# Four of sixteen weight merges rewritten as plain signs and multiply-adds

## The diff under test

For steps 9, 11, 13 and 15 of each pair, ScalarE makes one pass over both sequences (1024 columns) that turns the mask into 2 x mask - 1, with immediate scale and bias. VectorE then makes two multiply-adds of 512 columns, one for each sequence: sign times `coeff` (a scalar per partition, read through a pointer) plus W. The other twelve steps stay at two ScalarE passes of 512 columns and one VectorE addition of 1024. The plain steps also leave out the `mask_seen` increment.

```diff
@@ -229,6 +229,7 @@
         TABLES = 3 + 2 * E
+        PLAIN = (9, 11, 13, 15)
@@ -430,6 +431,10 @@
             def to_sign(q, s):
 
+                if s in PLAIN:
+                    act.wait_ge(mask_ok[s], 16 * (q + 1))
+                    nc.scalar.activation(slot(s, False), slot(s), ACT.Copy, scale=2.0, bias=-1.0).then_inc(sign_ok, 1)
+                    return
                 act.wait_ge(mask_ok[s], 16 * (q + 1)).then_inc(mask_seen, 1)
                 for b in range(2):
                     ins = nc.scalar.activation(slot(s, False)[:, b, :], slot(s)[:, b, :], ACT.Identity,
@@ -622,6 +627,14 @@
                 h, k = part_of(s)
                 if isinstance(q, int) and q == 0:
                     dve.wait_ge(q_diag, k + 1)
+                if s in PLAIN:
+                    for b in range(2):
+                        ins = nc.vector.scalar_tensor_tensor(
+                            out=slot(s, False)[:, b, :], in0=slot(s, False)[:, b, :],
+                            scalar=coeff_sb[:, bass.ds(2 * q + b, 1)],
+                            in1=q_raw[:, k, HALF * h:HALF * h + HALF], op0=ALU.mult, op1=ALU.add)
+                    ins.then_inc(w_ok, 1)
+                    return
                 wide = q_raw[:, k, HALF * h:HALF * h + HALF].unsqueeze(1).to_broadcast([P, 2, HALF])
                 nc.vector.tensor_tensor(slot(s, False), slot(s, False), wide, ALU.add).then_inc(w_ok, 1)
```

## The computation

```python
def _L3_cond_ref(hidden_states, W, b, coeff, mask):
    output = jnp.einsum('bsi,oi->bso', hidden_states, W) + b
    sign = (2 * mask - 1).astype(hidden_states.dtype)
    diff = jnp.einsum('bsi,bio->bso', hidden_states, sign)
    return output + diff * coeff[:, None, None]

x = x + _L0_cond_ref(x, itok_B_0_2, ...)     # linear + low-rank, per sequence
x = x + _L1_cond_ref(x, ..., itok_B_0_15)    # 64x64 matrix along the tokens, per sequence
x = x + _L2_cond_ref(x, itok_B_0_7, ...)     # linear + gated low-rank experts
x = x + _L3_cond_ref(x, L3_cond_W, L3_cond_b, condB_coeff, mask)
```

## Where the time went without the edit

| | |
|---|---|
| median of 3 runs | 642.84 us |
| profiled execution, its own time | 641.93 us |
| profiled execution, span of the core | 640.1 us |
| granted TensorE clock, mean | 1.00 |
| TensorE (PE) busy | 631.5 us, 99% |
| VectorE (DVE) busy | 450.4 us, 70% |
| ScalarE (ACT) busy | 468.6 us, 73% |
| DMA | 266 GB/s, mean over the span |

### Its profile

One profiled execution on the slowest core, in us unless ns is written; L12 is line 12 of the kernel. 1 busy time (PEld: TensorE's weight loads), 2 busy tenths in 40 slices (PEclk: granted clock), 3 DMA queues, 4 the chain that ended last, 5 costly groups with the idle time before them and its releaser, 6 DMA issues.

```text
span 640.1 us, 13073 instructions
## 1 busy us (share of the span) xinstructions
PE 631.5 (99%) x4222; PEld 437.5 (68%) x4222; DVE 450.4 (70%) x699; ACT 468.6 (73%) x740; POOL 13.6 (2%) x25
## 2 busy tenths in 40 slices
PE   8999999998999999999999999999999999999997
PEld 7999999863757575757474747474747474748473
DVE  5722212389978787878787878787878787878774
ACT  5422113489888888888879797979797979797973
POOL 3200000200000000000000000000000000000000
PEclk9999999999999999999999999999999999999999
DMA  8511050999697969796979797979797979797950
GB/s 329 159 63 37 33 188 21 337 372 384 234 342 263 355 251 346 258 355 253 347 260 350 257 343 265 343 265 331 277 341 267 336 273 332 276 328 280 338 220 33
DMA packets 89521, 170.26 MB, mean 266 GB/s; under 512 B 9763, under 2 KB 14755, under 8 KB 89507
## 3 DMA queue, kind: packets, MB, share of 16 engines
q1 hardware_dynamic: 89218, 169.69, 75.1%
q10 hardware_dynamic: 288, 0.40, 0.3%
HBM read 161.67 MB, written 8.39 MB: 266 GB/s over the span
## 4 chain that ended last, share of the span: by engine, by line
PE 96%; ACT 2%; DMA 1%; issue 1%; DVE 0%; ACTq 0%; POOL 0%; POOLq 0%
PE d L897 32%; PE c L859 26%; PE r L779 8%; PE r L836 8%; PE c L779 5%; PE c L873 3%; PE r L823 3%; PE d L779 3%; PE turn_ps L881 3%; ACT w_right L435 2%; PE c L871 1%; PE r L868 1%; DMA m_raw<-in_w 1%; PE c L897 1%; PE c L806 0%
## 5 line engine op out<-in xcount | busy, mean ns | idle before, releaser
L435 ACT ACTIVATE w_right<-mask_right,minus_c,twice_c 128x512 f32<-128x512 int32 x256 | 188.1, 804 | 0.0
L435 ACT ACTIVATE w_left<-mask_left,minus_c,twice_c 128x512 f32<-128x512 int32 x256 | 185.6, 803 | 0.1
L626 DVE TENSOR_TENSOR w_right<-w_right,q_raw 128x1024 f32<-128x1024 f32 x128 | 154.1, 1223 | 36.8 <-ACT w_right L435 36.7
L859 PE MATMUL c<-pv_hi,yt 128*128 128x448 f32 (+1 forms) x512 | 163.9, 386 | 0.0
L626 DVE TENSOR_TENSOR w_left<-w_left,q_raw 128x1024 f32<-128x1024 f32 x128 | 154.7, 1221 | 7.3 <-ACT w_left L435 6.4
L897 PE MATMUL d<-w_right,x3t 128*64 128x512 f32 (+1 forms) x512 | 112.7, 587 | 3.1 <-DVE w_right L626 3.1
L897 PE MATMUL d<-w_left,x3t 128*64 128x512 f32 (+1 forms) x512 | 115.2, 592 | 0.0
L859 PEld LDWEIGHTS c<-pv_hi,yt 128*128 128x128 f32 x512 | 96.2, 188 | 17.3
L859 PE MATMUL c<-pv_lo,yt 128*128 128x512 f32 (+1 forms) x256 | 97.3, 380 | 0.0
L897 PEld LDWEIGHTS d<-w_right,x3t 128*64 128x64 f32 x512 | 36.0, 137 | 77.1 <-issue 54.4
L897 PEld LDWEIGHTS d<-w_left,x3t 128*64 128x64 f32 x512 | 33.9, 136 | 57.5 <-issue 47.5
(11 more groups left out here) (112 smaller groups left out, 687.5 us busy)
## 6 DMA issues: line engine op xcount, KB each, us to landing
mask_left<-in_mask SPq DMA_DIRECT2D x128, 512.0 KB, 6.8
mask_right<-in_mask SPq DMA_DIRECT2D x128, 512.0 KB, 8.7
x_in<-in_x SPq DMA_DIRECT2D x16, 512.0 KB, 6.3
out_x<-out_sb SPq DMA_DIRECT2D x31, 256.0 KB, 4.8
a_raw<-in_labelers SPq DMA_DIRECT2D x32, 128.0 KB, 4.2
q_raw<-in_w3t SPq DMA_DIRECT2D x8, 512.0 KB, 5.2
m_raw<-in_m2ext SPq DMA_DIRECT2D x7, 580.0 KB, 9.4
m_raw<-in_w SPq DMA_DIRECT2D x6, 512.0 KB, 3.2
```

Of the source, the lines that this page charges most:

```text
L435: ins = nc.scalar.activation(slot(s, False)[:, b, :], slot(s)[:, b, :], ACT.Identity, scale=twice_c[:, bass.ds(2 * q + b, 1)], bias=minus_ ...
L626: nc.vector.tensor_tensor(slot(s, False), slot(s, False), wide, ALU.add).then_inc(w_ok, 1)
L859: ins = mm(c_ps[h][:, 0:n_cols], yt[:, k, a, :], b[:, k, cols], start=(k == 0 and n == 0), stop=False)
```

## A guess before measuring

The prediction took TensorE to bound the kernel nearly everywhere, waiting only 3.1 us for merged weights. Gains of 1.1 us in pair 0 and 0.6 in the last pair summed to 1.7, giving 641.2 us, range 640.2 to 642.6.

## On the chip

Run time stayed within half a per cent, down by 0.36%.

With the change the kernel takes 640.25 us (median of 6 runs, 639.88 to 641.32), against 642.76 us for the kernel before over 6 runs on the same chip (641.81 to 643.12). The ratio is 0.9964, with a 95% interval of 0.9954 to 0.9974: faster by about 0.36%, or 1.7 to 3.0 us. The profiled execution took 641.32 us with a span of 639.5 us.

The account below looks back on a forecast made before the run.

Parts of the forecast that it names:

- Nothing in the middle pairs: Fourteen middle pairs: a shorter ScalarE pass gains nothing; VectorE takes on less than 1 us per pair, within its idle time.
- ScalarE's pass: Pair 0, steps 9, 11, 13, 15: a plain step costs ScalarE about 0.96 us, 0.45 less than 1.41.
- VectorE becomes the limit in the first pair: Pair 0, steps 8 to 15: VectorE needs about 10.0 us against 11.1, so about 1.1 us gained.
- The last pair: Last pair, steps 13 to 15: two become plain, saving some 0.6 us of TensorE's 0.86 us wait.
- The sum: Whole kernel: 1.1 us from pair 0 plus 0.6 us from the last pair, 1.7 us off.
- the two terms: The gains forecast in pair 0, about 1.1 us, and in the last pair, some 0.6 us.
- The prediction's way to a slower kernel: Pair 0 and last pair: 1.0 us multiply-adds cost 1.5 and some 0.5 us, about 644.8 us; slower by over 0.2%: 0.06.

## Review

### Why the prediction was right

The main cause: TensorE waits for merged weights in only two places, the second half of the back products of the first pair and the end of the last pair, and the change shortens both. The rest of the first pair after its first back product fell from 18.47 to 17.31 us, the front of the second pair from 17.69 to 17.53, and the last pair from 32.22 to 31.66: 1.16 + 0.16 + 0.56 = 1.88 us. With nine instead of seven throwaway matmuls at the start, which evens out the setup, the kernel took 642.25 us without the change and 640.26 with it, 1.99 us less.

- *Nothing in the middle pairs* was forecast. Right. From the first back product of the second pair to the front of the last one it is 432.68 us before and 432.67 after, though ScalarE is busy 24.6 us less there and VectorE 10.1 us more. With the change in those fourteen pairs alone that stretch was 432.67 us. That kernel still measured 642.28 us against 643.33, a fall that no stretch after the setup shows. The scatter of the start, told below, is its likely source, but that was not shown for it.
- *ScalarE's pass.* About 0.96 us a plain step instead of 1.41 was forecast, by way of the 1062 ns of another Copy of 1024 columns; it came to 1049 ns, and 0.94 us from start to start (143.71 to 144.65 in the timeline). The Trainium skill (ScalarE: Activation LUTs, What ACT_TABLE_LOAD costs) gives a pass with immediate scale and bias as 186 ns plus 0.833 ns a column, 93 ns more for each pointer operand, with back-to-back passes overlapping by about 93 ns. An estimate by it is 1039 ns for the plain pass and 798 ns for the old one with two pointers and 512 columns; the trace agrees, with 1049 and 805 ns.
- *VectorE becomes the limit in the first pair,* said the forecast. Right. Two multiply-adds were put at 1.3 to 1.4 us; they take 1.41 us, and 1.32 us to the start of the next operation (147.44 to 148.76 in the timeline). An even and an odd step take VectorE 2.46 us and ScalarE 2.35. The forecast of 1.1 us for this pair measured 1.16. With a plain addition in place of the multiply-adds, which leaves out `coeff`, the stretch shrank by another 0.50 us, which shows that they hold it.
- *The last pair.* 0.6 us was forecast and 0.56 measured; the wait fell from 0.86 to 0.31 us. The parts were less exact. The forecast took 0.2 us that VectorE gives back from 0.9 us of ScalarE, which leaves 0.7 and not 0.6, and what VectorE gives back is nearer 0.4: ScalarE's passes for the last three steps take 0.93 us less (4.33 to 3.40 us), of which 0.56 reach TensorE. About 0.2 us goes because the two multiply-adds of the last step take 1.41 us, where the addition took 1.23. Another 0.2 us goes because they start late: ScalarE is through with that step at 629.65 us, but VectorE is still adding step 14 (from 628.73) and starts them at 629.88. The forecast had no term for this wait.
- *A gain that was not forecast.* The front of the second pair is 0.16 us shorter. VectorE is through with the first pair sooner, so its copy of the low-rank columns (`low`) no longer keeps TensorE waiting (0.38 us for the weight load before, none after). With the plain steps in the first pair alone this front shrank as much (17.52 us), and with them in the middle pairs alone not at all (17.69).
- *The time.* The sum was 1.7 us where the stretches show 1.88, and 641.2 us was forecast where 640.25 was measured, only 0.05 us above the low end of the stated range. About 0.2 us of the miss is the second pair and the rounding of the two terms. The largest part, about 0.6 us, is that the medians of the two kernels as they are differ by 2.5 us; with the start evened out they differ by 1.99. The start is the likely source of these 0.6 us, which also lie within the interval of the 2.5 (1.7 to 3.0), so that the time stayed inside the range owes something to luck. Whether the new code makes the quick start likelier, or the few runs of each kernel fell so by chance, stays open: only profiled runs show their start. The times hint at the first: with the plain steps in the middle pairs alone six of eleven runs took under 642.4 us, of the kernel before three of 24 in the same series.

The prediction's way to a slower kernel, multiply-adds of 1.0 us each, did not come: one takes 747 ns.

### What to carry to other kernels

When one engine is busy 99% of the span, look for the few stretches in which it does wait, and price a change to another engine there alone: 29.8 us off ScalarE were worth 1.9 us, at the ramp into the steady pairs and at the end. In such a stretch work out the pace of each engine in the chain after the change, since moving work from one to the other hands over the limit; here VectorE took it at 2.46 us for two steps against 2.35. For differences of 0.3%, compare stretches cut at the same instructions in both traces before trusting the difference of two spans or of two medians.

### What the runs showed of the hardware that was not expected

The start of TensorE varies between profiles by as much as the change is worth. After seven throwaway matmuls and a pause of 1.1 to 1.35 us for the first weights, matmuls of 386 to 388 columns started 0.175 us apart from about 7 us on in the profile of the kernel before, and 0.325 us apart until about 10 to 11 us in the five profiles of kernels with plain steps. Mostly by this the first back product came between 136.3 and 138.4 us. Each kernel has one profile, so that the start also varies between runs of one kernel is read from the two lumps of its times only. With nine throwaway matmuls and a pause of 0.29 to 0.45 us both profiles were at the quick pace by 7.7 us, and the range of the times of the kernel without the change shrank from 2.2 to 0.8 us, its median by 0.8 us. The granted clock in the profile's rows reads 1.00 in all these stretches, yet 388 columns in 0.325 us are 1.2 a nanosecond and in 0.175 us 2.2, which is near the two levels of TensorE's clock, 1.2 and 2.4 GHz. The Trainium skill (TensorE: Matmul & The Clock Gate, Part 1: The HAM clock gate) says that the number of matmuls at the low level at a kernel's start differs between runs of one kernel; the pace in these traces, of different kernels, fits that, the granted clock in the rows does not show it.

A small one beside it: in two of the profiles (the change in the first pair alone, and in the last pair alone) the front of the first pair, from its first matmul to its first back product, took 17.67 and 17.77 us instead of 17.40, and in the second of these the chain that ended last runs through a mask transfer of 7.42 us there.
